# A routed decoder layer: early full expert blocks, opening loads on two queues, setup inside the first steps

## The chip, the cores and the metric

The kernel runs on one core of a Trainium2 chip. Times are device microseconds (us); the figure for a kernel is the median of its runs. The core has five engines with an instruction stream each: TensorE (PE, matmuls; its weight loads are shown as PEld), VectorE (DVE), ScalarE (ACT), GpSimd (POOL) and SyncE (SP, which here only issues DMAs). They wait for one another through semaphores.

## The reference

A decoder layer on 128 sequences of 64 tokens, 128 features each, with layer norms after each of three parts:

```python
x = _layernorm(x + attn(x))          # low-rank q and kv, rotary, 16 heads over 4 kv heads, causal
x = _layernorm(x + xattn(x, ctx))    # 16 heads, strided mask, keys and values from ctx
x = _layernorm(x + ffn(x))           # 4 experts, one per token
```

where the feed-forward part takes for each token the expert with the greatest gate logit:

```python
gate_logits = jnp.einsum('bld,de->ble', x, Wg) + bg
idx = jnp.argmax(jax.nn.softmax(gate_logits, axis=-1), axis=-1)
h = jax.nn.gelu(jnp.einsum('bld,edf->belf', x, W1) + b1[None, :, None, :], approximate=False)
y = jnp.einsum('belf,efd->beld', h, W2) + b2[None, :, None, :]
out = jnp.einsum('beld,ble->bld', y, jax.nn.one_hot(idx, N_EXPERTS))
```

## The kernel before, in words

All is float32. The 8192 tokens are 64 tiles of 128 rows. The first part of the program (both attentions, both norms, the gate) is a software pipeline: 78 steps `t`, and in each step every engine does the stage of tile t, of tile t-1, and so on up to tile t-14. The order in a step is written out by hand for each engine in its `step` function, and semaphores named for the value they guard (`qkv`, `rc`, `rs`, `kr`, `base`) hold the engines together. Tile 63 enters in step 63; steps 64 to 77 are the drain, in which ever fewer stages are left.

In stage 11, every four tiles, DVE adds the counts of the four tiles to `base`, the next free row of each expert, and makes row numbers (`ipos`). In stage 14 POOL scatters the tile's 128 rows by an indirect DMA (L1019) to `routed_rows`, a DRAM table with a region for each expert; a row carries its token number with it.

The second part goes over 19 blocks of 512 rows of one expert each: SP loads the expert's weights (`wr`, L333) and the rows (`xr`, L341), PE transposes the rows (L560), does the hidden matmuls (L538) and the down matmuls (L544), ACT the gelu, DVE the sum, the norm and the token numbers, POOL `rstd` and the scatter to `out` (L1042). Which expert and which first row a block has is computed by DVE after the last step (L905 to L923): from `base` come the number of blocks for each expert, their running sum, and from it two tables of 32 integers in `sched_i`. A region that ends inside a block is filled up with pad rows, whose token number is out of range, so that they are not stored; SP writes these pads to the ends of the regions (L324). Before the first row load SP waits for all scatters and all pads:

```python
for n in range(8):
    sp.wait_ge(routed[n], 16 * (TILES // 8))
sp.wait_ge(padded, 16 * (EXPERTS + SPARE))
```

PE starts its blocks behind waits for the last tile's values, the last of them `after(pe, S.base, TILES // 4 - 1)`.

The opening: SP issues the loads of the weights of the low-rank projections, of a table of constants (`cst`: identity, cosines, sines, masks), of the other weights and bias rows, of prepared contents for `vb` (eight tiles of values with ones at fixed places), `pd` and `w5`, and after them the first tiles of x (L303, L307). PE multiplies the low-rank weights (L364 to L366) and DVE copies the product to `wqkv` (L706 to L708). DVE casts constants to bfloat16 (L689 to L700). PE makes the product of `bv` and `Wo` (L369), which DVE adds to `bo_b`, and spreads the experts' last biases `b2` to rows (L517), from which ACT copies one row (L662) and stores it. All of this, and the wait `pads_loaded`, stands ahead of step 0 on its engine. In step t, PE makes the tile's q, k and v (L393), DVE the rotation (`rc`, `rs`), ACT copies v to `vb` (L612) and k to `kr` (L627), POOL adds `qk`, PE transposes q and k (L507, L508).

Of the kernel before, what the change touches and what calls it, by code (L numbers as in the profile page):

```python
# [15 lines left out]
P = 128  # L16
# [25 lines left out]
SPARE = EXPERTS - 1  # L42
ROW = 132
# [26 lines left out]
def constants():  # L70
# [96 lines left out]
def build(nc, x, xT_in, cT_in, consts, wqaT, wqb, wkvaT, wkvb, wsmall, brow, brows, wpack, out):  # L167
# [7 lines left out]
    with ExitStack() as ctx:  # L175
# [53 lines left out]
        sched_f = sb("sched_f", [1, 8, 32])  # L229
        sched_i = sb("sched_i", [1, 3, 32], I32)  # L230
# [31 lines left out]
        cst_loaded, lat_loaded, wsm_loaded, bb_loaded, bcol_loaded = (sem(n) for n in ("cst_loaded", "lat_loaded", "wsm_loaded", "bb_loaded", "bcol_loaded"))  # L262
# [15 lines left out]
        def _(sp):  # L278
# [4 lines left out]
            sp.dma_start(cst[:], consts).then_inc(cst_loaded, 16)  # L283
            sp.dma_start(wsm[:], wsmall).then_inc(wsm_loaded, 16)
            sp.dma_start(bout_b[:], brows[0:1, :].broadcast_to([P, E])).then_inc(bb_loaded, 16)
            sp.dma_start(bo_b[:], brows[1:2, :].broadcast_to([P, E])).then_inc(bb_loaded, 16)
            sp.dma_start(bg_b[:], brow[0:1, 2 * E:2 * E + EXPERTS].broadcast_to([P, EXPERTS])).then_inc(bb_loaded, 16)
            sp.dma_start(bk_c[:], brow[0:1, 0:E].rearrange("o (p c) -> (o p) c", c=1)).then_inc(bcol_loaded, 16)
            sp.dma_start(bq_c[:], brow[0:1, E:2 * E].rearrange("o (p c) -> (o p) c", c=1)).then_inc(bcol_loaded, 16)
            sp.dma_start(b2_c[:], wpack[:, :, WCOLS - FC - 1:WCOLS].rearrange("e p c -> p e c")).then_inc(bcol_loaded, 16)  # L290
            vlo, vhi = _C["vpad"]
            for i in range(8):
                sp.dma_start(vb[i][:], consts[:, vlo:vhi]).then_inc(pads_loaded, 16)
            clo, chi = _C["cmat"]
            wlo, whi = _C["wconst"]
            for i in range(2):
                sp.dma_start(pd[i][0:4 * H, :], consts[0:4 * H, clo:chi]).then_inc(pads_loaded, 16)
                sp.dma_start(w5[i][:, 5 * H:], consts[:, wlo:whi]).then_inc(pads_loaded, 16)
# [21 lines left out]
            sp.wait_ge(lat_loaded, 80)  # L320
            sp.wait_ge(S.ends_done, 1)
            for e in range(EXPERTS):
                end = sp.value_load(ends_i[0:1, e:e + 1], min_val=e * REGION, max_val=e * REGION + TOKENS)
                sp.dma_start(xs[bass.ds(end, BLOCK), :].rearrange("(p k) c -> p (k c)", k=BK), padrows[:]).then_inc(padded, 16)  # L324
            sp.wait_ge(S.expert_done, 1)
            sp.wait_ge(S.sched_done, 1)

            def load_weights(j, k):
                if live(j, BLOCKS):
                    expert = sp.value_load(sched_i[0:1, 0, bass.ds(j, 1)], min_val=0, max_val=EXPERTS - 1)  # L330
                    after(sp, S.y_ps, j - 4)
                    after(sp, S.xrb, j - 4)
                    sp.dma_start(wr[k % 4][:], wpack[expert]).then_inc(w_loaded[k % 4], 16)  # L333
                    sp.dma_start(b2b[k % 4][:], b2_rows[bass.ds(expert, 1), :].broadcast_to([P, E])).then_inc(w_loaded[k % 4], 16)

            def load_rows(j, k, i):
                if live(j, BLOCKS):
                    row = sp.value_load(sched_i[0:1, 1, bass.ds(j, 1)], min_val=0, max_val=DUMMY + (SPARE - 1) * BLOCK)
# [17 lines left out]
        def _(pe):  # L356
# [326 lines left out]
        def _(dve):  # L683
# [4 lines left out]
            dve.wait_ge(cst_loaded, 16)  # L688
# [413 lines left out]
```

## Time and profile before

| what | value |
|---|---|
| median of 3 runs | 705.82 us (705.53 to 706.57) |
| the profiled execution | 706.2 us, span 704.4 us |
| PE busy | 630.4 us (89%) |
| DVE busy | 550.5 us (78%) |
| ACT busy | 511.1 us (73%) |
| POOL busy | 456.6 us (65%) |
| mean granted clock of PE | 0.958 |

The span goes from the first to the last instruction; the time of the execution is 1.8 us longer. Busy shares are averages over the whole span: the page's 40 slices show PE at 9 tenths from slice 3 to slice 26, and at 8, 7, 3, 5 and 9 from slice 27 on, where the drain, the change to the second part and its start lie.

### The profile page before, as it was taken

What the parts mean: (1) busy time and instruction counts of PE and PEld (TensorE: products, weight loads), DVE (VectorE), ACT (ScalarE), POOL (GpSimd) and SP (SyncE); (2) the same over time, 40 slices, a digit from 0 to 9 for tenths busy, and PEclk for the clock granted to TensorE, in tenths of its full rate; (3) what the DMA queues carried; (4) which work ended last, traced back from release to release, by engine and by line L of the source; (5) the groups of instructions that cost most, each with busy time, mean ns of one, the idle gap of its engine ahead of it and who ended that gap; (6) DMA issues with size and microseconds to landing.
All of it is one profiled execution on the core that took longest, in us unless ns stands there. A gap on an engine that the chain in (4) does not pass through costs nothing. (4 is left out here: it accounts for less than half of the span.)

```text
span 704.4 us, 19290 instructions
## 1 busy us (share of the span) xinstructions
PE 630.4 (89%) x6050; PEld 509.9 (72%) x6050; DVE 550.5 (78%) x2562; ACT 511.1 (73%) x1935; POOL 456.6 (65%) x761
## 2 busy tenths in 40 slices
PE   3789999999999999999999999998735999999960
PEld 2357888888888888888888888887623777777650
DVE  1368999999999999999999999998631556656640
ACT  1579999999999999999999999996302343343320
POOL 2335657777777777778777787875550366666673
PEclk9999999999999999999999999999756999999995
DMA  5101101111111111111111111101026354554210
GB/s 144 40 17 30 36 24 42 35 35 44 32 47 33 42 37 38 42 32 46 33 48 33 33 46 33 39 17 63 13 86 203 111 166 138 145 157 139 77 38 11
DMA packets 44837, 42.72 MB, mean 61 GB/s; under 512 B 8046, under 2 KB 36629, under 8 KB 44738
## 3 DMA queue, kind: packets, MB, share of 16 engines
q1 hardware_dynamic: 40256, 32.97, 16.9%
q0 software_dynamic: 4480, 8.53, 3.7%
q8 instruction: 50, 0.82, 0.5%
q14 instruction: 49, 0.40, 0.2%
q10 hardware_dynamic: 2, 0.00, 0.0%
HBM read 31.06 MB, written 11.20 MB: 60 GB/s over the span
## 5 line engine op out<-in xcount | busy, mean ns | idle before, releaser
L676 ACT ACTIVATE gl<-ps,wr 128x512 f32<-128x512 f32 x76 | 52.1, 687 | 85.1 <-PE ps L538 83.5
L1019 POOL DMA_INDIRECT routed_rows<-x,ipos x64 | 67.6, 1056 | 56.4 <-POOL x L1016 53.1
L1024 POOL TENSOR_TENSOR kx<-qTk,cst 128x512 f32<-128x512 f32 x64 | 66.7, 1042 | 48.1 <-ACT qTk L659 44.7
L1042 POOL DMA_INDIRECT out<-on,ids x76 | 75.1, 989 | 23.3 <-issue 22.7
L538 PE MATMUL ps<-xrT,wr 128*128 128x512 f32 x152 | 70.7, 609 | 0.9 <-DVE xrT L950 0.9
L544 PE MATMUL ps<-wr,gl 128*128 128x128 f32 x608 | 71.3, 275 | 0.1
L544 PEld LDWEIGHTS ps<-wr,gl 128*128 128x128 f32 x608 | 69.5, 192 | 0.8 <-issue 0.5
L646 ACT ACTIVATE pr<-ps,nmx 128x64 f32<-128x64 f32 x256 | 62.8, 372 | 0.0
L636 ACT ACTIVATE pr<-ps,nmx 128x64 f32<-128x64 f32 x256 | 60.1, 330 | 2.2 <-DVE nmx L810 2.2
L1049 POOL TENSOR_TENSOR rstd<-ve,cst 128x4 f32<-128x4 f32 x19 | 19.8, 1040 | 47.6 <-DVE ids L946 27.7
L538 PEld LDWEIGHTS ps<-xrT,wr 128*128 128x128 f32 x152 | 28.3, 196 | 29.9 <-issue 29.9
L950 DVE COPY xrT<-ps 128x512 f32<-128x512 f32 x19 | 13.2, 692 | 44.7 <-PE ps L560 43.3
L612 ACT COPY vb<-ps 64x16 f32<-64x16 f32 x256 | 42.5, 166 | 7.2 <-DVE rs L762 3.5
L1003 POOL TENSOR_TENSOR rstd<-ve,cst 128x1 f32<-128x1 f32 x64 | 38.4, 599 | 14.4 <-DVE ve L791 14.4
L990 POOL TENSOR_TENSOR rstd<-ve,cst 128x1 f32<-128x1 f32 x64 | 36.1, 565 | 15.9 <-DVE ve L741 15.4
L447 PE MATMUL ps<-kx,qTk 32*64 32x256 f32 x1024 | 45.4, 412 | 0.9 <-POOL kx L1024 0.8
L476 PE MATMUL ps<-pT,vb 128*32 128x128 f32 x1024 | 41.7, 281 | 0.0
L619 ACT ACTIVATE pr<-sm 128x512 f32<-128x512 f32 x64 | 40.3, 630 | 1.5
L998 POOL TENSOR_TENSOR qk<-rc,rs 128x160 f32<-128x160 f32 x64 | 35.0, 547 | 9.0 <-DVE rs L762 9.0
L406 PE MATMUL ps<-cst,pr 128*128 128x128 f32 x256 | 39.4, 277 | 1.4 <-ACT qTk L659 1.4
L602 ACT COPY pT<-ps 128x512 f32<-128x512 f32 x64 | 37.0, 578 | 4.3 <-PE ps L406 4.2
L416 PE MATMUL ps<-cst,pr 128*128 128x128 f32 x256 | 39.1, 276 | 0.0
(180 smaller groups left out, 2277.1 us busy)
## 6 DMA issues: line engine op xcount, KB each, us to landing
wr<-wpack SPq DMA_DIRECT2D x19, 514.5 KB, 3.5
xr<-routed_rows SPq DMA_DIRECT2D x19, 264.0 KB, 2.9
xT<-xT_in SPq DMA_DIRECT2D x64, 64.0 KB, 2.3
x_in<-x SPq DMA_DIRECT2D x64, 64.0 KB, 2.1
cT<-cT_in SPq DMA_DIRECT2D x64, 64.0 KB, 1.9
routed_rows<-padrows SPq DMA_DIRECT2D x7, 264.0 KB, 2.5
b2b<-b_rows SPq DMA_DIRECT2D x19, 64.0 KB, 3.5
out<-on,ids POOLq DMA_INDIRECT x76, 2.3
```

Of the source, the lines that this page charges most:

```text
L447: m = mm(bank[SEQ * bb:SEQ * (bb + 1), 0:G * SEQ], qTk[s % 2][SLOT * r:SLOT * (r + 1), SEQ * bb:SEQ * (bb + 1)], kx[s % 2][SLOT * r:SLOT * ...
L476: m = mm(ps3[SLOT * z:SLOT * (z + 1), 0:2 * P].rearrange("p (y b q) -> p y b q", y=2, b=2)[:, :, bb], vb[s % 8][:, SLOT * (2 * bb + gp):SL ...
L538: mm(hid[fc][:], hw_[:, fc * P:(fc + 1) * P], xrT[(k - 1) % 2][:], start=True, stop=True).then_inc(S.h_ps, 1)
L544: m = mm([bC, bD][(k - 1) % 2][:, q * E:(q + 1) * E], hg[:, fc, q * P:(q + 1) * P], hw_[:, FF + fc * E:FF + (fc + 1) * E], start=(fc == 0) ...
L612: m = cp(vb[s % 8][64 * g2:64 * g2 + 64, bb * 64:(bb + 1) * 64] .rearrange("p (gp z) -> p gp z", gp=2)[:, :, g2 * 16:g2 * 16 + DH], ps7[64 ...
L619: nc.scalar.activation(pr0[s % 2][:], sm0[s % 2][:], ACT.Exp).then_inc(S.ex0, 1)
L636: m = nc.scalar.activation(pr1[s % 2][:, h * SEQ:0+(h + 1) * SEQ], ps6[:, h * SEQ:(h + 1) * SEQ], ACT.Exp, bias=nmx2[s % 4][:, h:h + 1])
L646: m = nc.scalar.activation(pr1[s % 2][:, 256 + h * SEQ:256+(h + 1) * SEQ], ps2[:, h * SEQ:(h + 1) * SEQ], ACT.Exp, bias=nmx3[s % 4][:, h:h ...
L676: nc.scalar.activation(gl[(k - 1) % 2][:, fc, :], hid[fc][:], ACT.Gelu, bias=wr[(k - 1) % 4][:, FF + FC * E + fc:FF + FC * E + fc + 1]).th ...
L1019: Q.indirect_dma_start(xs, bass.IndirectOffsetOnAxis(ipos[s // 4 % 2][:, (s % 4):(s % 4) + 1], 0), x2[s % 8][:], None, bounds_check=DUMMY ...
L1024: tt(kx[s % 2][:].rearrange("p (b g k) -> p b g k", b=2, g=G), qTk[s % 2][:, P:2 * P].rearrange("p (b k) -> p b k", b=2).unsqueeze(2).broa ...
L1042: Q.indirect_dma_start(out, bass.IndirectOffsetOnAxis(ids[kb % 4][:, q:q + 1], 0), on[kb % 4][:, q, :], None, bounds_check=TOKENS - 1, oob ...
```

## The change

Three things are done.

**Early blocks.** A block is sure to be full once an expert has 512 more rows than the blocks ahead take. After 52 tiles at least ten such blocks exist, whatever the routing (`SURE` is 10). At the start of step 64 DVE computes the schedule of these ten from the counts of tiles 0 to 51 (`sure_schedule`), into `sure_i`, and in `taken` how many of them each expert has. SP loads blocks 0 to 9 by this table, behind the scatters of the first 52 tiles alone. The schedule of the other nine blocks (`schedule`) is computed by DVE behind the `xrT` copy of block 0, less the blocks taken; SP writes the pads ahead of the rows of block 3 and waits for all scatters and pads ahead of the rows of block 10. PE's own waits ahead of its blocks stay.

**Opening loads on two queues.** SP issues the four low-rank weights, the constants in two parts (identity, cosines and sines first, with a semaphore `rot_loaded` of their own), and then x. The bias columns, the other weights, the bias rows and the contents of `pd` and `w5` are issued by ACT. The ones in `vb` are no longer loaded: POOL sets them with 24 memsets.

**Setup inside the first steps.** DVE's casts, the product for `bo_b`, POOL's four products for `b2` and PE's `b2` matmul go from ahead of step 0 to the heads of steps 1, 2 and 3 (a function `setup(t)` of each engine).

```diff
+SURE_TILES = 52
+SURE_AT = 64
+SURE = (SURE_TILES * P - EXPERTS * (BLOCK - 1) + BLOCK - 1) // BLOCK
...
@@ SP
-            sp.dma_start(cst[:], consts).then_inc(cst_loaded, 16)
-            sp.dma_start(wsm[:], wsmall).then_inc(wsm_loaded, 16)
...
-            for i in range(8):
-                sp.dma_start(vb[i][:], consts[:, vlo:vhi]).then_inc(pads_loaded, 16)
...
+            sp.dma_start(cst[:, 0:rot], consts[:, 0:rot]).then_inc(rot_loaded, 16)
+            sp.dma_start(cst[:, rot:], consts[:, rot:]).then_inc(cst_loaded, 16)
...
+            def entry(j, row, top):
+                table, n = (sure_i, j) if j < SURE else (sched_i, j - SURE)
+                if n == 0:
+                    sp.wait_ge(S.expert_done, 1 if j < SURE else 2)
+                    sp.wait_ge(S.sched_done, 1 if j < SURE else 2)
+                return sp.value_load(table[0:1, row, n:n + 1], min_val=0, max_val=top)
...
             def load(j, k, i):
-                if isinstance(j, int) and j == 0:
+                if j == 0:
+                    sp.wait_ge(lat_loaded, 80)
                     load_weights(0, 0)
+                    for n in range(8):
+                        sp.wait_ge(routed[n], 16 * len(range(n, SURE_TILES, 8)))
+                if j == 3:
+                    load_pads()
+                if j == SURE:
                     for n in range(8):
                         sp.wait_ge(routed[n], 16 * (TILES // 8))
                     sp.wait_ge(padded, 16 * (EXPERTS + SPARE))
@@ PE
+            def setup(t):
+                if t == 1:
+                    pe.wait_ge(cst_loaded, 16)
+                    pe.wait_ge(S.setup_v, 12)
+                    pe.wait_ge(S.setup_p, 4)
+                    pe.wait_ge(bb_loaded, 64)
+                    mm(ps1[:, 0:E], W.bv.broadcast_to([P, P]), W.Wo, start=True, stop=True).then_inc(S.bv_ps, 1)
+                if t == 2:
+                    pe.wait_ge(S.bo_done, 1)
+                    pe.wait_ge(S.setup_p, 6)
+                    mm(ps1[:], K.ones, b2_d[:], start=True, stop=True).then_inc(S.bv_ps, 1)
+                if t == 3:
+                    pe.wait_ge(S.b2_sb, 1)
+                    pe.wait_ge(pads_loaded, 64)
@@ ACT
+            act.dma_start(bk_c[:], brow[0:1, 0:E].rearrange("o (p c) -> (o p) c", c=1)).then_inc(bcol_loaded, 16)
...
+            act.wait_ge(S.setup_p, 4)
...
+                if t == 3:
+                    act.wait_ge(S.bv_ps, 2)
+                    cp(b2_r[:], ps1[0:1, :]).then_inc(S.b2_sb, 1)
@@ DVE
+                if t == SURE_AT:
+                    sure_schedule()
...
+            def block_step_and_schedule(j, k, i):
+                block_step(j, k, i)
+                if j == 0:
+                    schedule()
```

What this moves shows in the order of the instructions. First SP, from the end of the tile loads to the first row load; TENSOR_LOAD reads a number of a table into a register. Before:

```order
L324 DMA routed_rows<-padrows 128x528
L330 TENSOR_LOAD sched_i [waits sched_done,expert_done]
L330 ISA x2
L333 ISA
L333 DMA wr<-wpack 128x1029
L334 ISA
L334 DMA b2b<-b_rows 128x128
L338 TENSOR_LOAD sched_i [waits routed5,routed4,routed6,routed3,routed7,routed2,padded,routed1,routed0]
L338 ISA x2
L341 ISA
L341 DMA xr<-routed_rows 128x528
```

and with the change:

```order
L304 DMA routed_rows<-padrows 128x528 x2
L318 TENSOR_LOAD sure_i [waits sched_done,expert_done,lat_loaded]
L318 ISA x2
L325 ISA
L325 DMA wr<-wpack 128x1029
L326 ISA
L326 DMA b2b<-b_rows 128x128
L318 TENSOR_LOAD sure_i [waits routed5,routed6,routed4,routed7,routed3,expert_done,routed2,sched_done,routed1,routed0]
L318 ISA x2
L333 ISA
L333 DMA xr<-routed_rows 128x528
```

The loads are the same; the table is another one, the counts that `routed` is compared with are lower, and the wait for `padded` is gone from here. The pads of the regions' ends (L310, L311) come later, ahead of the fourth row load.

Then PE's opening, up to the matmul of tile 2. Before:

```order
L366 MATMUL ps<-wkvb_s,wkvaT_s 128x32
L369 MATMUL ps<-wsm 128x128 [waits wsm_loaded]
L517 MATMUL ps<-b_d,cst 128x512 [waits setup_v,pads_loaded,cst_loaded,setup_p,bo_done,w_sb]
L393 MATMUL ps<-wqkv,xT 128x192 [waits xT_loaded0,b2_sb]
L507 MATMUL ps<-cst,qk 128x128 [waits kr]
L508 MATMUL ps<-cst,kr 128x128
L393 MATMUL ps<-wqkv,xT 128x192 [waits vb,xT_loaded1]
```

and with the change (L401 is what L393 was, L374 what L369 was, L378 what L517 was):

```order
L364 MATMUL ps<-wkvb_s,wkvaT_s 128x32
L401 MATMUL ps<-wqkv,xT 128x192 [waits xT_loaded0,rot_loaded,w_sb]
L515 MATMUL ps<-cst,qk 128x128 [waits kr]
L516 MATMUL ps<-cst,kr 128x128
L374 MATMUL ps<-wsm 128x128 [waits setup_p,bb_loaded,setup_v,cst_loaded]
L401 MATMUL ps<-wqkv,xT 128x192 [waits vb,xT_loaded1]
...
L515 MATMUL ps<-cst,qk 128x128 [waits kr,qTc]
L516 MATMUL ps<-cst,kr 128x128
L378 MATMUL ps<-b_d,cst 128x512 [waits setup_p,bo_done]
L401 MATMUL ps<-wqkv,xT 128x192 [waits vb,xT_loaded2]
```

The two setup products moved behind tile 0's and tile 1's transposes, each ahead of the next tile's matmul. Third, ACT at the same place. Before:

```order
L662 ACT_TABLE_LOAD
L662 COPY b_r<-ps 1x512 [waits bv_ps]
L664 DMA b_rows<-b_r 1x512 [waits b2_sb]
L612 COPY vb<-ps 64x2x8 [waits rs,setup_v,pads_loaded]
L612 COPY vb<-ps 64x2x8 x3
```

and with the change, behind eleven loads:

```order
L589 DMA w<-consts 128x64
L642 ACT_TABLE_LOAD [waits rs]
L642 COPY vb<-ps 64x2x8 [waits setup_p]
L642 COPY vb<-ps 64x2x8 x3
L657 COPY kr<-qk 128x128 [waits qk]
```

The table load, which stood at the very start without a wait, now has the wait for DVE's `rs` of tile 0 ahead of it.

## Rows read from the trace of the kernel before

**Rows 1.** Windows by stage: busy us (instructions) of each engine, granted clock, DMA share, GB/s.
```profile
17.49:57.73 40.24, 31.78 (x280) 20.44 (x281) 22.46 (x80) 28.62 (x116) 13.87 (x22) 1.00 0.10 28
57.73:462.15 404.42, 400.98 (x4531) 340.79 (x4530) 394.59 (x1907) 395.04 (x1622) 301.84 (x543) 1.00 0.14 37
462.15:495.00 32.85, 30.06 (x311) 25.91 (x309) 29.18 (x148) 25.78 (x98) 23.39 (x43) 1.00 0.13 45
495.00:505.00 10.00, 7.41 (x42) 6.69 (x43) 5.88 (x33) 3.76 (x15) 5.43 (x12) 0.81 0.02 8
505.00:521.27 16.27, 9.69 (x41) 7.15 (x40) 7.71 (x42) 2.69 (x10) 8.60 (x15) 0.50 0.06 18
521.27:535.71 14.44, 0.00 (x0) 0.03 (x1) 2.75 (x16) 0.00 (x0) 4.85 (x9) 0.50 0.54 163
535.71:542.00 6.29, 5.42 (x9) 2.53 (x10) 0.69 (x1) 2.19 (x3) 0.00 (x0) 0.50 0.91 286
```

Behind window and length the columns are PE, PEld, DVE, ACT and POOL.

**Rows 2.** Timeline of the hand-over: start, length, instruction, [idle before, released by].
```profile
521.12 0.15 DVE L806 TENSOR_TENSOR base<-ps,base 128x4 f32<-128x4 f32 x1
...
524.22 0.18 DVE L923 TENSOR_TENSOR sched_i<-sched_f,cst 1x32 int32<-1x32 f32 x1
...
529.07 0.99 POOL L1019 DMA_INDIRECT routed_rows<-x,ipos  x1 [0.86 <-POOL x L1016]
...
535.71 1.09 PE L560 MATMUL ps<-cst,xr 128*128 128x128 f32 x4 [14.93 <-DMA xr<-routed_rows]
```

**Rows 3.** Timeline of POOL in the drain: the scatter of tile 51.
```profile
481.11 1.06 POOL L1019 DMA_INDIRECT routed_rows<-x,ipos  x1 [0.87 <-POOL x L1016]
```

**Rows 4.** Timeline of the opening.
```profile
4.50 0.65 SPq L286 DMA_DIRECT2D bo_b<-brows  x1
...
6.63 0.61 PE L366 MATMUL ps<-wkvb_s,wkvaT_s 32*128 32x32 f32 x2
...
7.76 1.14 POOL L975 COPY x<-cst 128x1 f32<-128x1 f32 x8 [6.09 <-DMA cst<-consts]
...
8.52 0.79 PE L369 MATMUL ps<-wsm 128*128 128x128 f32 x2 [1.28 <-DMA wsm<-wsmall]
...
9.79 0.15 DVE L700 TENSOR_SCALAR bqs<-bq_c 128x1 f32<-128x1 f32 x1 [0.97 <-DMA b_c<-wpack]
9.91 1.46 POOL L980 TENSOR_TENSOR b_d<-cst,b_c 128x128 f32<-128x128 f32 x4 [1.00 <-DMA b_c<-wpack]
9.98 0.23 DVE L706 TENSOR_SCALAR wqkv<-ps 128x64 f32<-128x64 f32 x1
...
10.41 0.18 DVE L708 COPY wqkv<-ps 128x32 f32<-128x32 f32 x1
...
13.25 0.43 SPq L303 DMA_DIRECT2D xT<-xT_in  x1
...
14.78 2.05 PE L517 MATMUL ps<-b_d,cst 128*128 128x512 f32 x2 [5.47 <-DMA w<-consts]
...
16.87 0.57 ACT L662 COPY b_r<-ps 1x512 f32<-1x512 f32 x1 [14.86 <-PE ps L517]
...
17.49 1.01 PE L393 MATMUL ps<-wqkv,xT 128*128 128x192 f32 x2 [0.66 <-ACT b_r L662]
```

**Rows 5.** DMA issues of the first 24 us: size, median us from issue to landing.
```profile
bo_b<-brows SPq DMA_DIRECT2D x1, 64.0 KB, 4.3
```

**Rows 6.** Timeline of step 64 and of the drain, DVE and PE.
```profile
470.58 0.13 DVE L731 TENSOR_TENSOR LG<-ps,bg_b 128x4 f32<-128x4 f32 x1
...
471.16 0.27 PE L421 MATMUL ps<-mask,ident 128*128 128x256 bf16 x1
...
475.60 0.27 PE L381 MATMUL ps<-cst,pd 128*128 128x128 f32 x1
...
505.06 0.42 PE L381 MATMUL ps<-cst,pd 128*128 128x128 f32 x1
```

**Rows 7.** Timeline of the second part: the load of the gelu table.
```profile
539.80 1.28 ACT L676 ACT_TABLE_LOAD   x1 [21.24 <-PE ps L538]
```

More of the change, by code:

```diff
@@ L337, in load_rows @@
                 if live(j, BLOCKS):
[L338 removed]
+                    row = entry(j, 1, DUMMY + (SPARE - 1) * BLOCK)
                     after(sp, S.res_done, j - 4)
@@ new lines, in rows @@
+            def rows(f, n, spread, width, start):
+                chain(V.tensor_scalar(width, width, -float(BLOCK), float(REGION), ALU.mult, ALU.add))
+                chain(tt(spread, spread, width.unsqueeze(2).broadcast_to([1, EXPERTS, 32]), ALU.mult))
+                chain(V.tensor_reduce(f[:, 6, :], spread.rearrange("p e j -> p j e"), AX.X, ALU.add))
+                tt(n[:, 1, :], f[:, 6, :], start, ALU.add).then_inc(S.sched_done, 1)
+            t_, tnext, start_ = taken[:, 0:EXPERTS], taken[:, 1:EXPERTS + 1], taken[:, EXPERTS + 1:EXPERTS + 33]
@@ new lines, in _, with sure_schedule @@
+            low = taken[:, EXPERTS + 33:2 * EXPERTS + 33]
+            def sure_schedule():
+                after(dve, S.base, SURE_TILES // 4 - 1)
+                end = base[(SURE_TILES // 4 - 1) % 2][0:1, :]
+                chain(tt(sure_i[:, 2, 0:EXPERTS], end, K.ebase[0:1, :], ALU.subtract))
+                chain(V.tensor_scalar(sure_i[:, 2, 0:EXPERTS], sure_i[:, 2, 0:EXPERTS], BLOCK.bit_length() - 1, None, ALU.arith_shift_right))
+                full = sure_f[:, 0, 0:EXPERTS]
+                chain(V.tensor_copy(full, sure_i[:, 2, 0:EXPERTS]))
+                cum, spread = running(sure_f, full, sure_i)
+                dve.wait_ge(S.expert_done, 1)
+                rows(sure_f, sure_i, spread, full, K.jrow[0:1, :])
+                V.memset(taken[:, EXPERTS:EXPERTS + 1], 0.0)
+                chain(V.tensor_scalar(low, cum, float(SURE), None, ALU.min))
+                V.tensor_copy(taken[:, 0:1], low[:, 0:1])
+                chain(tt(taken[:, 1:EXPERTS], low[:, 1:], low[:, 0:EXPERTS - 1], ALU.subtract))
+                chain(V.tensor_scalar(start_, t_[:, 0:1].broadcast_to([1, 32]), float(BLOCK), None, ALU.mult))
+                chain(tt(start_, start_, K.jrow[0:1, :], ALU.add))
@@ new lines, in schedule @@
+            def schedule():
+                after(dve, S.base, TILES // 4 - 1)
+                end = base[(TILES // 4 - 1) % 2][0:1, :]
+                V.tensor_copy(ends_i[:], end).then_inc(S.ends_done, 1)
+                chain(tt(sched_i[:, 2, 0:EXPERTS], end, K.esub[0:1, :], ALU.subtract))
+                chain(V.tensor_scalar(sched_i[:, 2, 0:EXPERTS], sched_i[:, 2, 0:EXPERTS], BLOCK.bit_length() - 1, None, ALU.arith_shift_right))
+                need, left = sched_f[:, 0, 0:EXPERTS], sched_f[:, 0, EXPERTS:2 * EXPERTS]
+                chain(V.tensor_copy(need, sched_i[:, 2, 0:EXPERTS]))
+                chain(tt(left, need, t_, ALU.subtract))
+                _, spread = running(sched_f, left, sched_i)
+                chain(tt(need, need, tnext, ALU.subtract))
+                dve.wait_ge(S.expert_done, 2)
+                rows(sched_f, sched_i, spread, need, start_)
@@ L969, in _ @@
             for k in range(8):
-                m = Q.memset(x2[k][:, E:ROW], 0.0)
+                Q.memset(x2[k][:, E:ROW], 0.0)
+                m = Q.memset(vb[k][:], 0.0)
             m.then_inc(S.setup_p, 1)
             pool.wait_ge(S.setup_p, 3)
+            for k in range(8):
+                for g2 in range(2):
+                    m = Q.memset(vb[k][64 * g2:64 * g2 + 64, :].rearrange("p (a g c) -> p a g c", a=4, g=2)[:, :, g2, DH], 1.0)
+            m.then_inc(S.setup_p, 1)
+            pool.wait_ge(S.setup_p, 4)
             pool.wait_ge(cst_loaded, 16)
```

184 lines of the change are left out of this document (86 added, 98 removed).

## The prediction

> **What bounds the kernel now.** I read the windows by stage first, then the timelines of the two places where the stages leave TensorE (PE) idle. In the main loop, 57.73 to 462.15 [rows 1], PE, VectorE (DVE) and ScalarE (ACT) are each busy about 98% of 404.4 us, which is 56 steps of 7.22 us; the change leaves these steps alone. In the drain (462 to 521) the busy shares fall, PE from 30.06 of 32.85 us to 9.69 of 16.27. Then comes a hole: from 521.27 to 535.71 PE does nothing, 14.44 us. The timeline [rows 2] says why. DVE writes the last routing counts (`base`, L806) at 521.12, sixteen instructions of routing and schedule follow until 524.40, GpSimd (POOL) issues the last scatter at 529.07, and block 0's transposes (L560) start at 535.71, behind the load of their rows. In the opening [rows 4] tile 0's first matmul (L393) starts at 17.49. SyncE (SP) has issued twenty-four loads ahead of xT, which goes out at 13.25, and PE sits until 14.78 for the last pad load, then makes the `b2` rows (L517) and waits for ACT's copy of them.
>
> **The hand-over.** The first ten blocks now need the scatters of tiles 0 to 51 only. Tile 51's scatter ends at 482.17 [rows 3]. In the kernel before, 5.65 us lie between the end of the last scatter, 530.06, and block 0's transposes [rows 2]. The same chain would have block 0 ready at about 488, some 30 us before PE could use it. What is late next is the wait that PE keeps ahead of its blocks, for the last `base`: 521.12 + 0.15 = 521.27. So the 14.44 us go, less 0.1 for the wait itself: **-14.3**. The 6.29 us after the hole run at the lower of the two clock levels, 1.2 GHz (granted 0.50), and the 16 us ahead of it too [rows 1]. I take that stretch as unchanged. If PE comes up to 2.4 GHz sooner, at most half of it (3.1) is gained; worse than the lower level it can't be.
>
> The second schedule (15 chained instructions, some 3 us) now stands on DVE behind the xrT copy of block 0. I cost it at nothing: PE is in the hidden matmuls of block 0, DVE had 0.69 us of work in those 6.29 [rows 1], and it next owes PE the xrT copy of block 1. Without that cover it costs its 3 us. The pad stores wait on SP for it, ahead of the rows of block 3, which PE asks for three blocks later. POOL's last scatters run beside block 0, whose rstd POOL owes only two blocks in. Nothing.
>
> **The new chain in step 64.** DVE gets 18 more instructions at the head of step 64. Sixteen of this kind took 521.27 to 524.40, 0.20 us each [rows 2], so 3.6 us. Behind them waits all of DVE's step 64. PE asks first: its mask matmul L421 starts at 471.16 and needs the logits add (L731) of the same step, which ended at 470.73 [rows 6]. That slack of 0.4 us leaves 3.2. Can the drain swallow it? DVE idles 3.67 us in 462 to 495 [rows 1], but waiting for engines that will be late too. Bounds 0 (all of that idle absorbs it) and 3.6; I take **+3.2**, as DVE and PE run back to back at that place. PE then stands still for 3 us in mid-stream. The clock already dips once in 495 to 505 (granted 0.81, so 3.8 of 10 us at 0.50) with PE busy 7.41 [rows 1]. One such dip costs 0 (PE has slack) to 1.9 (half of 3.8); I take **+0.7**.
>
> **The opening.** Tile 0 needs `wqkv`, the rotation half of the constants and xT. `wqkv` can be there at 7.85: PE's last weight product ends at 7.24, and DVE's five copies, 9.98 to 10.59, take 0.61 [rows 4]. xT becomes the seventh load on SP, at about 4.0, one place ahead of bo_b's 4.50 [rows 4]. But the bytes that go ahead of it or beside it are much the same as those that were in when bo_b landed: 4.50 + 4.3 = 8.8 [rows 4, 5]. Ends: 7.85, and 9.79, when the last load ahead of the pads was in [rows 4]. I take 8.8, the row that counts the same bytes: 8.7 us earlier than 17.49.
>
> Much of this is given back, since work that stood beside the loads now stands in steps 0 to 3, on the path PE to DVE to ACT to PE. ACT's table load now waits for the first `rs` of DVE: 1.28, by the load ahead of the first gelu [rows 7]. The `bv` product is put ahead of tile 1's matmul: 0.79; the `b2` product ahead of tile 2's: 2.05; tile 3's waits for ACT's copy of b2_r, 0.57 [rows 4]. Sum 4.69. The Trainium skill (ScalarE: Activation LUTs, "What ACT_TABLE_LOAD costs") puts a switch at 1.28 us of load and 1.38 of drain; with the drain on the path the time would be 1.4 more.
>
> At nothing: POOL's 24 small memsets for `vb` (POOL sat 6.09 us until 7.76 for the constants [rows 4]), the eleven loads that ACT issues (ACT sat 14.86 us ahead of its first copy [rows 4]), DVE's casts in step 1 (POOL and ACT make `kr` meanwhile), and POOL's four `b2` products, 1.46 us [rows 4], beside the `bv` product and tile 1's matmul; without that cover they cost 1.5. The fill has idle time (PE 8.5 of 40.24 us [rows 1]), so half of the 4.7 might vanish. Net **-4.0**, bounds -7.3 (9.6 less 2.3) and -1.5 (7.7 less 4.7 and 1.5).
>
> **Sum.** -14.3 + 3.2 + 0.7 - 4.0 = -14.4. The profiled execution took 706.2 us (span 704.4), so 691.8 by its own time; the median of the runs, 705.82, is 0.4 lower: **691.4 us**.
>
> **Rivals.**
> 1. *The opening gives nothing.* Step 1 now waits for everything that ACT's queue loads, and for work on three engines at once; if these waits add the 4 us that the sum keeps, only the hand-over is left: 695.4. For: DVE, PE and POOL all have new waits in steps 1 to 3, on one another. Against: what they wait for was loaded by 9.79, and step 1 begins later than that.
> 2. *More than forecast.* The 3.2 and the dip vanish in the drain's idle time and the level rises a little sooner: 687. For: DVE idles 3.67 us there. Against: its waits are for engines that are late themselves.
> 3. *The stall costs the clock for long.* PE stands 3 us in step 64, the level falls and doesn't come back before 495. From 474 to 495 PE has some 18 us of work; a 128x128 matmul takes 0.42 instead of 0.27 at the lower level [rows 6], so 10 us more, of which the idle 2.8 [rows 1] is taken off: 7, so 698.5. For: 505 to 521 is all at 0.50. Against: the dip before it ended within 4 us with PE 74% busy. The Trainium skill (TensorE: Matmul & The Clock Gate, "Part 1: The HAM clock gate") has the low level as the default, released by activity; by that rule a stall is enough to lose it, and the dip in this trace (0.81 granted over 495 to 505) agrees.
> 4. *Slower.* The fill ends with the engines in another order, and each step of the main loop keeps a wait that it hadn't. DVE waits 9.8 us in these 56 steps, 0.18 each [rows 1]; at 0.30 more for each, 16.8 us are lost: 708.2. It decides from 14.4/56 = 0.26 us a step on. For: three engines are within 1% of each other, so an order that suits none is possible. Against: DVE's own work fills 97.6%, and the steps' instructions are unchanged.
>
> That the early blocks aren't full can't be: 52 tiles are 6656 rows, four experts leave at most 511 each over, and 4612 rows are more than nine blocks of 512, so ten.
>
> **How the numbers follow.** Forecast 0.59 (689 to 694.5), opening lost 0.15, more than forecast 0.15, clock lost 0.07, slower 0.04. From 687 to 697 lie the forecast, the first rival and half or more of the second, 0.82 or so; left out are the rest of it, the clock and the slower case. A measurement tells 0.2%, 1.4 us, from no change. Only rival 4 is not well below 704.4: faster 0.95, same 0.01, slower 0.04.
>
> **What would show it.** Right: L393 of tile 0 at 8 to 10 us; a table load ahead of the first `vb` copy; tile 4's matmul some 4 us earlier than before; 18 small DVE instructions ahead of the first step without `rc`, with PE idle some 3 us behind them; the first L560 (now L565) within 0.5 us of the last `base`; the block stage as long as it was. Wrong: PE still idle for rows between the last `base` and block 0; tile 4 no earlier than before; a granted clock of 0.50 between step 64 and the dip; a main loop that isn't 404 us from tile 7 to tile 63.

## The result and the profile after

The changed kernel took 693.38 us (median of 4 runs, 692.62 to 695.16), the kernel before 706.04 beside it: a ratio of 0.9824, with a 95% interval from 0.9803 to 0.9845. The forecast was 691.4, the range 687 to 697. The profiled execution took 692.6 with a span of 690.8, 13.6 less than the 704.4 of before. The windows by stage of the changed kernel answer to [rows 1], cut at the same events; the columns are those of [rows 1].

```profile
11.26:53.45 42.19, 30.14 (x284) 20.49 (x285) 24.27 (x93) 30.25 (x118) 15.96 (x32) 0.92 0.09 25
53.45:457.28 403.83, 401.08 (x4531) 340.81 (x4530) 394.05 (x1907) 394.89 (x1622) 301.88 (x543) 1.00 0.14 37
457.28:490.13 32.85, 27.91 (x277) 23.87 (x275) 27.61 (x138) 22.38 (x83) 18.52 (x34) 0.90 0.21 66
490.13:500.13 10.00, 7.52 (x56) 6.42 (x56) 7.51 (x41) 4.89 (x21) 7.08 (x15) 1.00 0.85 249
500.13:521.69 21.56, 13.74 (x66) 10.25 (x64) 11.21 (x61) 5.09 (x20) 11.91 (x21) 0.60 0.05 17
521.69:521.94 0.25, 0.00 (x0) 0.03 (x1) 0.22 (x3) 0.00 (x0) 0.08 (x1) 0.50 0.00 0
521.94:528.23 6.29, 5.41 (x9) 2.54 (x10) 3.83 (x17) 2.18 (x3) 3.40 (x6) 0.50 0.44 151
```

Read against [rows 1], the stages say where the 13.6 us come from.

| stretch | before | after | difference |
|---|---|---|---|
| start to tile 7's matmul | 57.73 | 53.45 | -4.28 |
| tile 7's to tile 63's matmul | 404.42 | 403.83 | -0.59 |
| tile 63's matmul to the last `base` | 58.97 | 64.26 | +5.29 |
| last `base` to block 0's transposes | 14.59 | 0.40 | -14.19 |
| block 0's transposes to the end | 168.69 | 168.86 | +0.17 |

The timeline of the hand-over in the changed kernel answers to [rows 2].

```profile
521.54 0.15 DVE L900 TENSOR_TENSOR base<-ps,base 128x4 f32<-128x4 f32 x1
...
521.94 1.09 PE L565 MATMUL ps<-cst,xr 128*128 128x128 f32 x4 [0.74 <-DVE base L900]
...
523.68 0.15 DVE L793 CAST ends_i<-base 1x4 int32<-1x4 f32 x1
...
523.91 5.83 PE L543 MATMUL ps<-xrT,wr 128*128 128x512 f32 x8 [0.88 <-DVE xrT L1011]
```

The hole is gone: block 0's transposes start 0.40 us after the last `base`, released by DVE's `base` and no longer by a load of rows. The second schedule begins on DVE (L793) only at 523.68, and PE's first hidden matmuls of block 0 (L543) start 0.23 us later, as the prediction placed both. The window 521.94 to 528.23 is at 0.50 as its like was, with 5.41 us of PE work in it against 5.42.

The timeline of step 64, DVE and PE, answers to [rows 6].

```profile
465.37 0.31 DVE L776 TENSOR_TENSOR sure_i<-base,cst 1x4 int32<-1x4 f32 x1
...
469.11 0.18 DVE L788 TENSOR_TENSOR taken<-taken,cst 1x32 f32<-1x32 f32 x1
...
469.54 0.13 DVE L825 TENSOR_TENSOR LG<-ps,bg_b 128x4 f32<-128x4 f32 x1
...
469.73 0.28 PE L429 MATMUL ps<-mask,ident 128*128 128x256 bf16 x1 [3.29 <-DVE LG L825]
```

The chain runs from 465.37 to 469.29, 18 instructions at 0.22 each. The logits add (L825) stands behind it, and PE's mask matmul waits 3.29 us for that. What follows is in windows of 5 us across that place (columns as above).

```profile
465.00:470.00 5.00, 1.71 (x15) 1.35 (x16) 4.45 (x26) 2.64 (x9) 1.01 (x2) 1.00 0.11 30
470.00:475.00 5.00, 5.00 (x48) 3.58 (x47) 3.49 (x15) 1.91 (x9) 3.61 (x7) 0.52 0.00 0
475.00:480.00 5.00, 4.31 (x30) 4.01 (x29) 4.35 (x23) 3.77 (x15) 1.52 (x3) 0.79 0.34 118
```

PE had 1.71 us of work in 465 to 470, and the level fell: 0.52 granted in 470 to 475, 0.79 in 475 to 480. From one logits add to the next, step 64 took 8.55 us (469.54 to 478.09) where it had taken 6.62 (470.58 to 477.20 in the kernel before).

The opening, in the timeline of all engines, answers to [rows 4].

```profile
4.03 0.43 SPq L290 DMA_DIRECT2D xT<-xT_in  x1
...
5.77 0.68 PE L362 MATMUL ps<-wqb_s,wqaT_s 64*128 64x64 f32 x2 [5.77 <-DMA wkvb_s<-wkvb]
...
11.26 0.98 PE L401 MATMUL ps<-wqkv,xT 128*128 128x192 f32 x2 [2.67 <-DMA xT<-xT_in]
...
13.19 1.28 ACT L642 ACT_TABLE_LOAD   x1 [13.19 <-DVE rs L856]
...
14.48 0.70 ACT L642 COPY vb<-ps 64x16 f32<-64x16 f32 x4
...
15.56 0.48 PE L515 MATMUL ps<-cst,qk 128*128 128x128 f32 x1 [3.32 <-ACT kr L657]
...
16.04 0.64 PE L374 MATMUL ps<-wsm 128*128 128x128 f32 x2
...
20.40 1.02 PE L378 MATMUL ps<-b_d,cst 128*128 128x512 f32 x2
```

xT goes out at 4.03, as forecast, but the matmul that needs it starts at 11.26, released by that load. The table load stands ahead of the first copy to `vb`, which starts 1.29 us after the load did. The `bv` product is now between tile 0's transposes and tile 1's matmul, and the `b2` product, 1.02 us, ahead of tile 2's.

The DMA queues of the first 6 us in the changed kernel (packets, MB, share; then issues with their size and us to landing):

```profile
DMA packets 1382, 0.56 MB, mean 94 GB/s; under 512 B 938, under 2 KB 1254, under 8 KB 1382
...
q10 hardware_dynamic: 1084, 0.40, 35.4%
q1 hardware_dynamic: 298, 0.16, 13.3%
...
cst<-consts SPq DMA_DIRECT2D x1, 553.0 KB, 7.2
...
xT<-xT_in SPq DMA_DIRECT2D x1, 64.0 KB, 7.1
```

In 6 us q10, the queue on which ACT issues, moves 1084 packets; q1, SP's, 298. 938 of the 1382 are under 512 bytes. The same view of the kernel before:

```profile
DMA packets 330, 0.59 MB, mean 98 GB/s; under 512 B 96, under 2 KB 256, under 8 KB 330
```

In the changed kernel xT takes 7.1 us to land, where bo_b, of the same size, took 4.3 [rows 5].

### The profile page after: what moved, and what is told of

Same layout as the page of the kernel before. It is cut to its first block and busy times, and to the rows that moved or that the text cites. A ratio compares the mean times of both kernels' runs of the same rounds, so it can differ in the third digit from the quotient of the medians.

```text
span 690.8 us, 19335 instructions
## 1 busy us (share of the span) xinstructions
PE 628.0 (91%) x6050; PEld 509.7 (74%) x6050; DVE 554.4 (80%) x2582; ACT 510.9 (74%) x1935; POOL 459.4 (66%) x785
## 5 line engine op out<-in xcount | busy, mean ns | idle before, releaser
L543 PE MATMUL ps<-xrT,wr 128*128 128x512 f32 x152 | 70.6, 608 | 0.9 <-DVE xrT L1011 0.9
L543 PEld LDWEIGHTS ps<-xrT,wr 128*128 128x128 f32 x152 | 28.2, 196 | 29.9 <-issue 29.9
L632 ACT COPY pT<-ps 128x512 f32<-128x512 f32 x64 | 37.0, 577 | 4.8 <-PE ps L414 4.8
L636 ACT COPY pT<-ps 128x512 f32<-128x512 f32 x64 | 38.1, 595 | 0.5 <-PE ps L424 0.5
L401 PE MATMUL ps<-wqkv,xT 128*128 128x192 f32 x128 | 33.1, 342 | 4.9 <-DMA xT<-xT_in 2.7
```

What stands on the lines that cost most here:

```text
L543: mm(hid[fc][:], hw_[:, fc * P:(fc + 1) * P], xrT[(k - 1) % 2][:], start=True, stop=True).then_inc(S.h_ps, 1)
```

## The experiments

Twelve kernels. The table gives the events of each one's profiled execution (start of the first q, k, v matmul of tiles 0, 7 and 63, the last `base`, block 0's transposes, the span) and the median of its runs.

| kernel | tile 0 | tile 7 | tile 63 | last base | block 0 | span | median |
|---|---|---|---|---|---|---|---|
| before | 17.49 | 57.73 | 462.15 | 521.12 | 535.71 | 704.4 | 706.04 |
| after | 11.26 | 53.45 | 457.28 | 521.54 | 521.94 | 690.8 | 693.38 |
| e1 early blocks alone | 17.65 | 57.52 | 462.04 | 526.13 | 526.54 | 695.3 | 697.16 |
| e2 opening alone | 11.31 | 54.66 | 458.59 | 519.31 | 533.83 | 702.9 | 702.53 |
| e3 chain spread | 11.12 | 54.80 | 458.69 | 516.99 | 517.40 | 687.2 | 688.51 |
| e4 ACT's loads later | 7.87 | 49.73 | 453.59 | 517.66 | 518.10 | 687.2 | 690.40 |
| e5 both, e3 and e4 | 8.00 | 50.90 | 454.92 | 515.42 | 515.82 | 684.8 | 685.78 |
| e6 PE busy in the stall | 11.46 | 53.00 | 457.02 | 520.83 | 521.24 | 690.1 | 694.18 |
| e7 e5 and table load early | 7.88 | 50.04 | 454.07 | 513.88 | 514.29 | 682.5 | 684.02 |
| e8 chain in step 70 | 11.46 | 54.89 | 458.96 | 520.40 | 520.81 | 689.6 | 691.22 |
| e9 xT ahead | 9.23 | 51.88 | 455.75 | 519.94 | 520.34 | 689.2 | 691.55 |
| e10 as e6, half | 10.89 | 53.57 | 457.46 | 519.40 | 519.80 | 688.2 | 690.74 |
| e11 e5 again | 8.52 | 51.76 | 455.50 | 515.35 | 515.75 | 684.0 | 686.08 |
| e12 e7 again | 7.90 | 49.01 | 452.72 | 511.38 | 511.78 | 680.0 | 682.78 |

The kernel before had a median of 705.52 beside e1 to e4, 705.66 beside e5 to e8 and 704.85 beside e9 to e12; ratios below are to those.

### The two halves of the change

**e1, the early blocks on the old opening.**

```diff
+                if t == SURE_AT:
+                    sure_schedule()
...
+                    table, n = (sure_i, j) if j < SURE else (sched_i, j - SURE)
```

> The kernel before with the early blocks alone (old opening). If the parts add up as the traces read, the hole goes (-14.2), the drain is 5.3 longer (3.3 of stall in step 64 and 2.0 at the lower clock level), the blocks are 0.2 longer: -8.7, so 697.3 us, and tile 0's first matmul stays at 17.5. Rival: the stall is less harmful without the new opening, or the longer drain comes from elsewhere: then below 695. A second rival, that the opening's gain is not its own but comes from the early blocks: 693.

697.16, a ratio of 0.9874 (0.9855 to 0.9893). From tile 63's matmul to the last `base` it takes 64.09 us, as the changed kernel does, and the hole is 0.41. The early blocks alone are worth 14.2 less 5.1.

**e2, the opening on the old schedule.**

```diff
-                if t == SURE_AT:
-                    sure_schedule()
...
+            block_steps(dve, block_step, 2)
```

> The kernel before with the new opening alone (loads on two queues, setup in steps 1 to 3), all blocks scheduled after the last step. By the traces tile 7's matmul comes 4.3 earlier and the main loop is unchanged within 0.6: 701.0 to 701.8 us. Rival: the gain in the opening is lost again in the main loop or the drain: 705 to 706.

702.53, a ratio of 0.9956 (0.9935 to 0.9977): 3.0 us gained, 0.7 less than the least expected. Its profiled execution, 704.73, is the longest of six (700.82 to 704.73); in it tile 7 comes 3.07 us earlier than before, and 1.75 is lost again in the drain, whose code is unchanged: 60.72 against 58.97, at 0.77 granted in 490 to 495 and 0.50 behind it, where the kernel before had 1.00 and 0.81 (the row 495 to 505 of [rows 1]).

The two ratios multiply to 0.9830, next to 0.9824: the halves add.

### The drain

**e3, the chain spread.** Each of the 18 instructions waits for the one ahead of it as before, but up to four at a time stand in steps 66 to 70, where DVE waits anyway; SP waits for the twelfth.

```diff
+            def spare(t, n):
+                if t < SURE_AT + 2:
+                    return
+                for _ in range(min(n, len(links))):
...
+                    spare(t, 4)
                     after(dve, S.sc, u)
```

> The changed kernel with the 18 instructions of the early schedule no longer in one piece at the head of step 64, but up to four at a time at the places of steps 66 to 70 where DVE waits for PE anyway. Theory: the piece itself made the stall of 3.3 and the stall lowered the clock; both go, the drain from tile 63's matmul to the last base is 59 to 60 us instead of 64.3, and the time is 688.5 to 689.5. Rival 1: the stall goes but the clock dips all the same (or the loads of the first blocks, which now fall into the drain, make it long): 690 to 691.5. Rival 2: DVE has no room for the work anywhere: 692 to 693.5, no change.

688.51, a ratio of 0.9759 (0.9738 to 0.9780). Tile 63 to the last `base` is 58.30 us, and 465 to 480 is at 1.00 granted. The 5.3 us of the drain come back whole, so the instructions aren't what cost, but where they stood: in the kernel before DVE waits 0.69 to 0.90 us for PE at each place that takes four of them. In the five kernels with the spread chain (e3, e5, e7, e11, e12) that stretch is 58.30 to 60.50 us; in the four with it in one piece in step 64 (after, e1, e4, e9) 64.07 to 64.26; in the two that have no chain (before, e2) 58.97 and 60.72.

**e6, PE kept busy in the stall.** Is the 1.85 us beyond the stall the price of the idleness? Spare matmuls fill it.

```diff
+                    if t == SURE_AT:
+                        after(pe, S.pTc0, SURE_AT - 3)
+                        for _ in range(24):
+                            mm(ps3[:, 0:P], K.ident, K.ident, start=True, stop=True)
```

> The changed kernel with 24 spare matmuls (128x128, f32, of the identity by itself, into a bank whose contents have been read and which is overwritten later) on TensorE where it stands still in step 64, behind the copy of the last values of that bank. VectorE's chain and the wait for its logits stay; TensorE is only busy while it waits. Theory (the 5.29 us that the drain grew are 3.4 of stall and 1.85 of lower clock that follows from the idleness): granted clock 1.00 in 470 to 480 instead of 0.52 and 0.79, 62.2 to 62.9 us from tile 63's matmul to the last base instead of 64.26, some 691.5 us. Rival (the clock falls for another reason, or it costs nothing there): 64 us again and the low level in 470 to 480, 693.4.

The clock stayed at 1.00 in 470 to 480, but 694.18 (0.9849, 0.9815 to 0.9883) and 63.81 us of drain missed the numbers. The dose was wrong: the 24 matmuls show as 48 instructions of 5.62 us and held PE until 471.94, 2.5 us after the logits had come (469.42). So it was run again with half.

**e10, half as many.**

```diff
-                        for _ in range(24):
+                        for _ in range(12):
```

> As the run with 24 spare matmuls, which took 5.62 us and held TensorE 2.3 us longer than the logits did, with 12 of them (2.8 us), so that TensorE is busy while it waits for the logits and free when they come. Theory (3.4 us of stall, and 1.2 to 1.9 of lower clock behind it): 1.00 granted in 470 to 480, the stall of 3.4 as before, the next step 6.6 us long as in the kernel before instead of 8.55, 61.5 to 62.8 us from tile 63's matmul to the last base, 691 to 692.2 us. Rival (the level is kept but nothing comes back, since VectorE sets the pace there): 63.8 or more, 693.4.

690.74, a ratio of 0.9797 (0.9776 to 0.9818), and 61.94 us of drain. The timeline of PE and the windows across step 64:

```profile
466.93 2.94 PE L431 MATMUL ps<-cst 128*128 128x128 f32 x24 [0.32 <-ACT pT L636]
469.91 0.28 PE L433 MATMUL ps<-mask,ident 128*128 128x256 bf16 x1
```

```profile
465.00:470.00 5.00, 4.62 (x37) 4.20 (x38) 4.45 (x24) 2.84 (x9) 1.19 (x2) 1.00 0.10 30
470.00:475.00 5.00, 5.00 (x64) 3.98 (x63) 4.94 (x24) 3.16 (x15) 3.64 (x8) 1.00 0.00 0
475.00:480.00 5.00, 4.14 (x45) 3.54 (x44) 3.91 (x22) 3.79 (x12) 2.67 (x6) 1.00 0.63 205
```

The spare work ends as the logits come; PE goes on at 469.91, just as late as the 469.73 of the changed kernel. But 470 to 480 is at 1.00 now, and step 64 takes 6.45 us from logits to logits (469.73 to 476.18) instead of 8.55. With the same wait, 2.3 us of the 5.29 come back. That is the part of the clock, shown apart from the stall. The Trainium skill (TensorE: Matmul & The Clock Gate, "Part 1: The HAM clock gate") has the lower level as the default, which activity releases; by that rule useless matmuls hold the higher level as useful ones do, and these rows agree. The reading rests on the traces: by time alone, 0.9797 and 0.9824, the intervals overlap.

Behind the same stall the dip isn't always as long. In e1, e4 and e9 the 10 us that hold it (470 to 480, 465 to 475, 465 to 475) are at 0.83 granted, where 470 to 480 of the changed kernel is at 0.66. There step 64 takes 7.75 to 7.81 us and step 65 5.90 or 5.91, less than in the changed kernel (8.55 and 6.63), but step 68 takes 6.14 to 6.34 instead of 4.92, so that all four have a drain of much the same length.

**e8, the chain in one piece, in step 70.**

```diff
-SURE_AT = 64
+SURE_AT = 70
```

> The changed kernel with its chain of 18 instructions in one piece as before, but at the head of step 70 instead of 64, where VectorE has idle time (in the kernel before it waited 1.09 us for TensorE's gate product there) and the granted clock has fallen by then anyway. Theory (the price is the chain less VectorE's slack at its place, and the clock is lost only where it was high): TensorE waits 2 to 3 us in step 70 instead of 3.3 in step 64, 1.00 granted in 470 to 480, 60.5 to 62.5 us from tile 63's matmul to the last base, 690 to 691.7 us. Rival (a drain that swallows it, the lower bound of the prediction): 59 us, 688. Other rival (any stall costs as much): 64, 693.4.

691.22, a ratio of 0.9793 (0.9757 to 0.9830), 61.44 us of drain: both inside the theory's numbers. PE's wait isn't, 3.20 us for the 2 to 3, and what PE waits for is another instruction than in step 64, in the timeline:

```profile
505.82 0.20 PE L446 MATMUL ps<-onehot,tri 128*128 128x20 bf16 x1 [3.20 <-DVE onehot L847]
```

The slack that the theory counted on isn't at that place. In the kernel before, DVE's 1.09 us of waiting stand ahead of the logits add of step 69, and ahead of that of step 70 it doesn't wait:

```profile
500.47 0.16 DVE L731 TENSOR_TENSOR LG<-ps,bg_b 128x4 f32<-128x4 f32 x1 [1.09 <-PE ps L397]
...
505.73 0.16 DVE L731 TENSOR_TENSOR LG<-ps,bg_b 128x4 f32<-128x4 f32 x1
```

So this run doesn't show what slack would have taken off a chain in one piece. The clock, at 0.50 from 500 on and so ahead of the chain's start at 501.49, had nothing to lose. From the logits add of step 69 to that of step 70 it takes 9.2 us instead of 5.3, 3.9 more; the whole drain is only 2.5 longer than 58.97, in the main since step 68 took 4.92 instead of 6.06, without the dip of [rows 1]. One chain of 18 small instructions costs 3.9 us on its way in step 70, 5.3 with its clock in step 64 and nothing that shows when it is spread.

### The opening

**e4, ACT's loads later.** ACT waits for the low-rank weights ahead of its first load.

```diff
+            act.wait_ge(lat_loaded, 64)
             act.dma_start(bk_c[:], brow[0:1, 0:E].rearrange("o (p c) -> (o p) c", c=1)).then_inc(bcol_loaded, 16)
```

> The changed kernel with ACT's eleven loads issued only after the four low-rank weights are in. Theory: xT lands late (7.1 us after its issue) because ACT's loads, with 4 and 20 byte pieces, take the DMA engines while the low-rank weights and the constants are due; the low-rank weights land at about 4.4 instead of 5.8 and tile 0's first matmul comes at 9 to 10 instead of 11.3; time 692 or a little less, if what follows doesn't wait for the bias rows instead. Rival: it is SP's own constants (777 KB) ahead of xT in one queue: the first matmul stays at 11 or comes later, as the other loads now come behind it, and the time is 693.4 or more.

690.40, a ratio of 0.9782 (0.9761 to 0.9803), more than expected. From its timeline:

```profile
4.34 0.69 PE L362 MATMUL ps<-wqb_s,wqaT_s 64*128 64x64 f32 x2 [4.34 <-DMA wkvb_s<-wkvb]
...
7.87 1.01 PE L401 MATMUL ps<-wqkv,xT 128*128 128x192 f32 x2 [0.71 <-DVE wqkv L718]
```

The DMA view has xT's landing:

```profile
xT<-xT_in SPq DMA_DIRECT2D x1, 64.0 KB, 3.7
```

The weights are there at 4.34 instead of 5.77, xT lands 3.7 us after its issue instead of 7.1, and tile 0's matmul starts at 7.87, behind `wqkv` and no longer behind xT. The loads that ACT issues had held up those of SP. The Trainium skill (DMA: Bandwidth & Descriptors, "Issuing engines are not separate DMA queues") has loads from several engines run on the same DMA engines and interleave, so that a second issuer saves issue time alone; by that rule the loads issued in parallel slow the first ones down, and 7.1 against 3.7 us agrees.

**e9, xT ahead of the second part of the constants.** Was it the queue of xT itself?

```diff
-            sp.dma_start(cst[:, rot:], consts[:, rot:]).then_inc(cst_loaded, 16)
...
                     sp.dma_start(xT[k % 4][:], xT_t[t]).then_inc(xT_loaded[k % 4], 16)
+                if t == 0:
+                    sp.dma_start(cst[:, rot:], consts[:, rot:]).then_inc(cst_loaded, 16)
```

> The changed kernel with tile 0's xT issued on SyncE ahead of the second part of the constants (553 KB) instead of behind it; ScalarE's loads stay as early as in the change. Theory (xT is late because ScalarE's 1084 small packets share the DMA engines with SyncE's loads, not because of what stands ahead of it in its own queue): the first part of the constants still takes some 6 us to land, xT lands with it or just behind at 9.0 to 9.8, and tile 0's first matmul comes at 9.2 to 10.2 instead of 11.26, far from the 7.87 that holding back ScalarE's loads gave; the constants' second part lands a little later and gives some of it back at tile 1; 692 to 693.4 us. Rival (its own queue held it back): 7.9 to 8.5, and 690.4 as with the loads held back.

691.55, a ratio of 0.9805 (0.9784 to 0.9827).

```profile
3.56 0.43 SPq L289 DMA_DIRECT2D xT<-xT_in  x1
...
5.70 0.69 PE L363 MATMUL ps<-wqb_s,wqaT_s 64*128 64x64 f32 x2 [5.70 <-DMA wkvb_s<-wkvb]
...
9.23 1.00 PE L402 MATMUL ps<-wqkv,xT 128*128 128x192 f32 x2 [0.71 <-DVE wqkv L718]
```

Tile 0's matmul starts at 9.23, inside the theory's numbers, but not for its reason: it is released by DVE's `wqkv`, not by xT. The time is 0.45 below the theory's least, 692. So both stories hold a part. Of the 3.39 us between 11.26 and 7.87, 2.03 go with xT's place behind the 553 KB of constants, and 1.36 with the low-rank weights, which come 1.36 later (5.70 against 4.34) as long as ACT's loads run beside them. Behind the 553 KB, but with ACT's loads issued only from 4.32 on, xT was in time in e4 and e5, and in e11 tile 0's matmul waited for it until 8.52: the 11.26 took both.

**e5 and e11, the spread chain and the later loads together.**

```diff
+            act.wait_ge(lat_loaded, 64)
...
+                    spare(t, 4)
```

> Both edits together: the sure chain spread over the waits of steps 66 to 70, and ScalarE's loads held back until the low-rank weights have landed. Theory (a stall with its clock in step 64, and ScalarE's small loads in the way of the opening, two separate losses): they add. Tile 0's first matmul at about 7.9 as with the loads alone, 403.8 us of main loop, 58.3 us from tile 63's matmul to the last base as with the spread chain alone; by the ratios 0.9759 x 0.9782 / 0.9824 = 0.9717, 685.5 us (684 to 687). Rival: the drain's length hangs on how the steps arrive there, and the gain of one is lost in the other: 688 or more.

> The kernel with the spread chain and the held-back loads once more, beside the next run on the same chip, to price the early table load: 685.0 to 686.3 us.

685.78, a ratio of 0.9712 (0.9689 to 0.9736), then 686.08, 0.9728 (0.9711 to 0.9745). The two losses are separate, and both come back, though the drain took 60.50 and 59.85 us instead of the 58.3 expected.

**e7 and e12, ACT's table load at the start as well.**

```diff
+            act.wait_ge(S.setup_p, 1)
+            cp(den[3][0:1, :], padrows[0:1, 0:1])
             act.wait_ge(lat_loaded, 64)
```

> Spread chain and held-back loads as in the run before it, and a one-element copy of zeros as ScalarE's first instruction, so that its table load stands at 1 to 2.5 us and not behind the first rs. Theory (the 1.28 us of the table load are on the path of the opening, as the prediction's sum has it): tile 1's to 4's first matmuls some 1.3 us earlier than without it, and about 1.3 us off the time. Rival (the fill's idle time covers it): tile 4's matmul where it was within 0.3, and the same time within 0.7.

> The same with ScalarE's table load at the start once more. Theory (about half of the 1.28 us is on the path, since the bv product now waits for a load in its place): 0.5 to 0.8 less than the run beside it, 684.4 to 685.5. Rival (all of it, or more): 1.3 less or more, 684.0 or below. Other rival (none): within 0.2.

684.02, a ratio of 0.9691 (0.9665 to 0.9718), then 682.78, 0.9682 (0.9659 to 0.9705). Beside e5 the intervals overlap; beside e11 they don't, and 3.3 us less is the rival's side, not the 0.5 to 0.8 that I expected. The timelines of tile 0 in e11 and in e12:

```profile
8.52 0.98 PE L404 MATMUL ps<-wqkv,xT 128*128 128x192 f32 x2 [1.40 <-DMA xT<-xT_in]
...
10.45 1.28 ACT L646 ACT_TABLE_LOAD   x1 [10.45 <-DVE rs L891]
...
11.74 0.70 ACT L646 COPY vb<-ps 64x16 f32<-64x16 f32 x4
...
12.81 0.48 PE L518 MATMUL ps<-cst,qk 128*128 128x128 f32 x1 [3.31 <-ACT kr L661]
```

```profile
7.90 1.01 PE L404 MATMUL ps<-wqkv,xT 128*128 128x192 f32 x2 [0.70 <-DVE wqkv L723]
...
10.20 0.70 ACT L648 COPY vb<-ps 64x16 f32<-64x16 f32 x4 [7.97 <-DVE rs L893]
...
11.28 0.48 PE L518 MATMUL ps<-cst,qk 128*128 128x128 f32 x1 [2.37 <-ACT kr L663]
...
12.25 0.77 PE L377 MATMUL ps<-wsm 128*128 128x128 f32 x2 [0.29 <-DMA bg_b<-brow]
```

In e11 tile 0's transposes (L518) start 4.29 us behind its matmul, in e12 3.38; in e5 and e7 it is 4.57 and 3.66. So 0.91 of the load's 1.28 lie on the path there, in both pairs. Tile 1's matmul gains less: it starts 5.20 behind tile 0's in e11 and 4.91 in e12, 5.48 in e5 and 5.53 in e7, since the `bv` product ahead of it now waits for a load, 0.29 us in e12 and 0.63 in e7. From tile 0's to tile 7's matmul it is 43.24 in e11 and 41.11 in e12, 42.90 in e5 and 42.16 in e7: 2.1 and 0.7 less. Not all of that is the table's: the `b2` product took 1.33 in e7 and 1.92 in e5, which no edit accounts for. The rest of the 3.3 (the drain was 59.85 and 58.66, tile 0 0.62 apart) isn't explained by the table, and I leave it open. e12 is the shortest of all kernels here, 22 us below the kernel before.

## Why the prediction was right where it was, and where it wasn't

- **The hole, -14.3: -14.19.** Block 0 starts 0.40 behind the last `base`, as far as PE's own waits let it. e1 gives the same.
- **The second schedule and the pads, nothing: 0.17 more in the block stage.** The cover held: the schedule lies beside block 0's hidden matmuls.
- **The main loop, unchanged: 404.42 and 403.83.** The fourth rival needed 0.26 us more in each step; none is there. (Its premise was loose: PE is busy 99.1%, DVE 97.6 and ACT 97.7 [rows 1], so the three are 1.6 points apart and not within 1%.)
- **The chain in step 64, +3.2: +3.44.** The mask matmul comes 12.45 us after tile 63's matmul instead of 9.01 (471.16 in [rows 6] and 462.15). An instruction took 0.22 instead of 0.20. The bound of nothing, a drain that absorbs it, is out for a chain in one piece, here and in step 70, at neither of which DVE has slack; spread over DVE's waits, the drain did absorb it (e3).
- **The clock, +0.7: +1.85 net.** This term was mis-sized. I took one dip as 0 to 1.9 and a value near the lower end, since PE had slack. From the late mask matmul to the next logits add it took 8.36 us instead of 6.04, and step 65 took 6.63 instead of 5.91: 3.04 lost. Of that 1.2 returned later, most of it in step 68 (4.92 instead of 6.06), where 490 to 500 ran at 1.00 and the dip of [rows 1] didn't come. A granted clock of 0.50 behind step 64 is what the text had named as a sign that it is wrong; it came, for some 7 us. The third rival (7 us of price) went too far: from 480 on the level was 1.00.
- **The opening, -4.0: -4.28, and both of its parts were wrong.** Tile 0's matmul came at 11.26, not at 8.8, and outside the bounds of 7.85 to 9.79 and the 8 to 10 named as a sign. The step that failed is "the bytes that go ahead of it or beside it are much the same": the bytes were, but they were now issued by two engines at once, 1382 packets in 6 us, 938 of them under 512 bytes, against 330 with 96 such in the kernel before (0.56 and 0.59 MB). With ACT's loads held back the bound from the weights, 7.85, was exact: 7.87 in e4. And of the 4.69 given back, 1.95 are seen (40.24 from tile 0's to tile 7's matmul before [rows 1], 42.19 after). In this execution the `b2` product ran at the higher level, 1.02 us instead of 2.05 [rows 4]; with the same opening it took 1.92 in e3, and there 43.68 lie between the two matmuls, 3.44 given back. The rest of the 4.69 I take to be hidden in the fill's idle time, as the text allowed for half; no run shows that by itself. An error of 2.5 in the one part met an error of 2.7 in the other. That they cancel is luck, and in part that of this execution: over the six kernels with this opening (after, e2, e3, e6, e8, e10) 1.3 to 3.4 are given back, and tile 7's matmul comes 2.8 to 4.7 earlier than before.
- **The table load.** The sum had all of its 1.28 on the path; 0.91 of it is, up to tile 0's transposes, in both pairs (e5 and e7, e11 and e12). What is left of that at tile 7 can't be told from the differences of 0.7 and 2.1 us there. The Trainium skill (ScalarE: Activation LUTs, "What ACT_TABLE_LOAD costs") puts 1.38 of drain behind the load; in this trace the copy behind it starts 1.29 after the load does, so the measurement decides against the 1.4 more that the sum would have had.

In sum -14.2 + 5.3 - 4.3 - 0.6 + 0.2 = -13.6, where the forecast had -14.4. By medians 12.7 are gained; the executions of the changed kernel spread over 2.5 us, and the profiled one is the shortest of them.

## What to carry to other kernels

A serial chain of small instructions in front of a step in which two engines run back to back cost most of its length here (3.4 of 3.9 us), and then the clock that the idle engine lost; spread over places where its engine waits anyway, it cost nothing that these runs show. Loads moved to a second queue made no room on the DMA engines here: hold back what isn't needed first, and read what each early load takes to land, not only when it is issued. When a net term comes out right, look at its parts: here two errors of some 2.5 us in the opening hid one another, and the part that had gone wrong was worth 3.0 us (0.9824 less 0.9782 of the time).

## What the runs showed of the hardware that was not expected

The same product at the same place of the same opening, `b2` in step 2, took 1.02 us in after, e4 and e6, 1.33 in e7 and 1.91 or 1.92 in e2, e3, e5, e8, e9, e10, e11 and e12. The one in e3:

```profile
20.46 1.92 PE L381 MATMUL ps<-b_d,cst 128*128 128x512 f32 x2
```

From tile 0's to tile 7's matmul that makes 41.54 to 42.19 us in the first three and 42.65 to 43.68 in those of the others whose table load is where the change puts it (e2, e3, e5, e8, e9, e10, e11), about 1 us that no edit accounts for. The granted clock of 15 to 20 and of 20 to 25 us reads 1.00 in after and in e3 alike, though in after a mask matmul takes 0.42 at 17.11 and 0.27 at 21.58: in these openings the durations tell the level, and that figure doesn't.
